# Layer 0's local attention two steps sooner, matmuls without use between its steps, and the last item's cross maxima together

**Profile.** The page is one execution under the profiler, slowest core; times in us unless marked ns, Lnnn a source line. Parts: engine busy times, 40 slices in busy tenths (PEclk is TensorE's granted clock), DMA queues, the critical chain, the costliest instruction groups (busy, mean ns, idle before and its releaser), DMA issues.

```text
span 1690.4 us, 29399 instructions
## 1 busy us (share of the span) xinstructions
PE 1370.9 (81%) x10426; PEld 616.9 (36%) x10550; DVE 1119.1 (66%) x4007; ACT 923.6 (55%) x1711; POOL 483.0 (29%) x643
## 2 busy tenths in 40 slices
PE   3564756776747899999999999999999999998856
PEld 3443545453323333333333333333333333333322
DVE  2457787875668777867667676767777777773231
ACT  0114454544531456566666666666666666676733
POOL 3153334332260305140414141414141413201010
PEclk9665565558867999999999999999999999999966
DMA  6241213103022403020212121212111121201010
GB/s 221 40 73 26 37 22 39 22 2 50 1 66 64 103 7 58 14 48 6 45 21 40 25 41 25 41 25 40 26 37 29 32 34 27 40 9 25 8 31 7
DMA packets 63843, 63.52 MB, mean 38 GB/s; under 512 B 25699, under 2 KB 58083, under 8 KB 62456
## 3 DMA queue, kind: packets, MB, share of 16 engines
q1 hardware_dynamic: 49344, 43.28, 14.0%
q0 software_dynamic: 13248, 14.08, 4.3%
q10 hardware_dynamic: 1104, 4.26, 0.7%
HBM read 15.67 MB, written 1.05 MB: 10 GB/s over the span
## 4 chain that ended last, share of the span: by engine, by line
PE 46%; DVE 12%; issue 9%; ACT 6%; POOL 3%; DMA 1%; SPq 1%; POOLq 0%; DVEq 0%; ACTq 0%
PE PS L1053 42%; DVE minus_max L1767 4%; PE PS L1113 4%; ACT probs L820 1%; ACT hidden L827 1%; DVE out_normed L1747 1%; DMA room<-room 1%; DVE stats L1735 1%; DVE ctx_keys_stacked L1764 1%; DVE cross_minus_max L1942 1%; ACT out_channels L808 1%; DVE x_state L1753 1%; POOL rstd L623 1%; POOL room L731 1%; POOL room L734 1%
## 5 line engine op out<-in xcount | busy, mean ns | idle before, releaser
L820 ACT ACTIVATE probs<-PS 128x512 f32<-128x512 f32 x768 | 449.9, 595 | 300.2 <-PE PS L1053 238.3
L1767 DVE TENSOR_REDUCE minus_max<-PS 128x1 f32<-128x512 f32 x512 | 347.4, 687 | 185.4 <-PE PS L1053 183.0
L1053 PE MATMUL PS<-probs,values 128*32 128x256 f32 (+1 forms) x4096 | 276.0, 368 | 0.1
L623 POOL TENSOR_TENSOR rstd<-ve,minus_half 128x4 f32<-128x4 f32 x48 | 49.3, 1026 | 725.4 <-DVE ve L1742 725.4
L1764 DVE CUSTOM_DVE_ANT_0 ctx_keys_stacked<-PS,self_bias 128x512 bf16<-128x512 f32 x256 | 171.7, 688 | 91.3 <-PE PS L1053 75.9
L1053 PE MATMUL PS<-room 128*128 128x512 bf16 (+1 forms) x381 | 140.3, 382 | 8.1 <-DVE minus_max L1767 2.6
L827 ACT ACTIVATE hidden<-PS 77x512 f32<-77x512 f32 x192 | 111.7, 591 | 54.4 <-PE PS L1053 54.3
L1053 PEld LDWEIGHTS PS<-probs,values 128*32 128x32 f32 (+1 forms) x4096 | 87.6, 121 | 141.1 <-issue 84.7
L1053 PE MATMUL PS<-out_channels,weights 128*128 128x512 f32 x184 | 104.9, 683 | 17.6 <-ACT out_channels L808 9.7
L1942 DVE TENSOR_REDUCE cross_minus_max<-PS 128x4 f32<-128x308 f32 x192 | 89.5, 472 | 32.2 <-PE PS L1053 28.8
L1053 PE MATMUL PS<-k_stacked,q_stacked 48*64 48x64 bf16 (+1 forms) x700 | 86.3, 279 | 29.6 <-DVE minus_max L1850 14.8
(11 more groups left out here) (214 smaller groups left out, 2405.5 us busy)
## 6 DMA issues: line engine op xcount, KB each, us to landing
room<-room SPq DMA_DIRECT2D x96, 64.0 KB
room<-qk_parts SPq DMA_DIRECT2D x144, 32.0 KB
k_stacked<-qk_parts POOLq DMA_DIRECT2D x144, 32.0 KB, 3.2
room<-qk_parts POOLq DMA_DIRECT2D x144, 32.0 KB, 3.4
weights<-in_wpack ACTq DMA_DIRECT2D x1, 3200.0 KB
q_stacked<-qk_parts SPq DMA_DIRECT2D x48, 64.0 KB
k_stacked<-qk_parts SPq DMA_DIRECT2D x48, 64.0 KB
room<-out_rows SPq DMA_DIRECT2D x48, 64.0 KB
```

The lines of the kernel that those rows point to most:

```text
L623: g.tensor_tensor(rstd_[:, :], ve_[:, :], mhalf[:, :], ALU.pow).then_inc(done, 1)
L820: a_.activation(GP[:, 4 * (grp % 2) + p % 4, :], PS[:, EXP_BANK["b_exp", u], :], ACT.Exp).then_inc(S["b_exp"], 1)
L1053: return t_.matmul(o, a, m, start=start, stop=stop, **kw)
L1767: v.tensor_reduce(mneg[:, t, 2 * j + i:2 * j + i + 1], PS[:, MAX_BANK["a_used", 64 * n + a], :], AX.X, ALU.max, negate=True).then_inc(S["a ...
```

**Starting point.**

- median of 3 runs: 1689.88 us (1686.31 to 1692.05)
- profiled execution: 1692.27 us, span 1690.4 us
- PE busy: 1370.9 us (81%)
- DVE busy: 1119.1 us (66%)
- ACT busy: 923.6 us (55%)
- POOL busy: 483.0 us (29%)
- mean granted TensorE clock: 0.877

**Task.**

```python
def _topk_cross_attn(h, ctx, w_q, b_q, w_kv, b_kv, w_co, b_co):
    ...
    scores = jnp.einsum('bqhd,bkhd->bhqk', q, k) / jnp.sqrt(jnp.float32(D)).astype(h.dtype)
    top_s, top_i = jax.lax.top_k(scores, TOPK)
    attn = jax.nn.softmax(top_s, axis=-1)
    v_bh = jnp.transpose(v, (0, 2, 1, 3))
    vg = jnp.take_along_axis(v_bh[:, :, None, :, :], top_i[..., None], axis=3)
    o = jnp.einsum('bhqk,bhqkd->bqhd', attn, vg).reshape(B, L, C)
    return o @ w_co + b_co
...
    x = _L0_xcond_ref(x, cond_1024, ctx_1024, ...)
    x = _L1_xcond_ref(x, cond_1024, ctx_1024, ...)
    x = _L2_xcond_ref(x, cond_1024, ctx_1024, ...)
    x = _L3_xcond_ref(x, cond_1024, ctx_1024, ...)
```

**Patch.** It does three things. The points of layer 0's local attention from Z_A to Z_V come up to two points sooner; Z_OUT and Z_NORM stay. In the slots 1 to 4 of layer 0, TensorE issues `kept_busy` at three places of a point: six matmuls of the identity with itself into the first scores bank, whose result nobody reads, at the points before TOP (slots 2 to 4), at the third and fourth point of the units 0 to 6, and at all points from unit 7 on; from TOP on it waits until the scores that were issued have been copied. In the last slot with cross maxima (s = N) the 16 units of the maxima stand at four points, four at each, and their transposes and row copies follow two points behind; the queue issues the copy of the max rows ahead of the store of the item before, and the first cross values of the last item wait for that item's state (c2_x).

```diff
--- before.py
+++ after.py
@@ -320,13 +320,21 @@
             n, a = (s + 1, p - A_FROM) if p >= A_FROM else (s, 64 - A_FROM + p)
             return (n, a) if item(n)[0] else (None, None)
 
+        def cross_at(s, p):
+
+            return [u for u in range(16) if (XA_LAST if s == N else XA_AT)[u] == p]
+
+        def cross_turn(s):
+
+            return XA_LAST[15] + 2 if s == N else XM_TURN
+
         MAX_BANK, MAX_FREED, held = {}, {}, {}
         for s in range(-1, N + 1):
             turn = 0
             for p in range(POINTS):
                 units = [("a_used", 64 * n + a) for n, a in (maxima_at(s, p),) if n is not None]
-                if item(s - 1)[0] and p in XA_AT:
-                    units.append(("xa_used", 16 * (s - 1) + XA_AT.index(p)))
+                if item(s - 1)[0]:
+                    units += [("xa_used", 16 * (s - 1) + u) for u in cross_at(s, p)]
                 for kind, u in units:
                     if item(s - 1)[0] and XA_AT[0] <= p <= XA_AT[-1]:
                         bank = (BANK_A[1], BANK_A[0], BANK_1)[turn % 3]
@@ -587,12 +595,14 @@
                     sp.wait_ge(S["zf_up_ps"], 4 * B)
                     zeros_and_ones(QS2, 0)
                     unroll(3)
+                if s == N:
+                    max_rows_in((QX, QX), mTx, S["xa_mT"], n1, S["xa_rows"])
                 if B * (NL - 2) <= s - 2 < N:
                     b = s - 2 - B * (NL - 2)
                     sp.wait_ge(S["c2_x"], 2 * (s - 1))
                     sp.dma_start(out[b].rearrange("(t p) c -> p t c", p=P), xs[:, T * b:T * b + T, :]).then_inc(
                         S["stored"], 16)
-                if item(n1)[0]:
+                if item(n1)[0] and s < N:
                     max_rows_in((QX, QX), mTx, S["xa_mT"], n1, S["xa_rows"])
                 if item(s + 2)[0]:
                     queries_in(s + 2, 0)
@@ -962,7 +972,7 @@
                         if 2 * n + half:
                             act.wait_ge(half_rows(1 - half), 32 * (n + half))
                         rows_out(mT, turn_bank(n, half), S["a_mTps"], 2 * n + half, S["a_mT"], 24)
-                if l1 and p == XM_TURN + 1:
+                if l1 and p == cross_turn(s) + 1:
                     rows_out(mTx, BANK_1, S["xa_mTps"], n1, S["xa_mT"])
                 if item(s)[0] and p == 3:
 
@@ -1189,6 +1199,8 @@
                 pe.wait_ge(S["xb_exp"], 16 * n + 4 * quad + 4)
                 if quad == 0:
                     pe.wait_ge(S["xb_kv"], 2 * n + 2)
+                    if n == N - 1:
+                        pe.wait_ge(S["c2_x"], 2 * n)
                     pe.wait_ge(S["v_in"], 2 * min(n + 3, N))
                 if quad == 2:
                     pe.wait_ge(S["xb_u"], 2 * n + 1)
@@ -1277,9 +1289,20 @@
                              start=u == 0, stop=u == 7, skip_group_check=True)
                 ins.then_inc(S["t_pv"], 1)
 
+            def kept_busy(s, p):
+
+                k, phase = divmod(p - TOP, 4)
+                if not 1 <= s <= B or (s == 1 and k < 0) or (0 <= k < 7 and phase < 2):
+                    return
+                if p >= TOP:
+                    pe.wait_ge(S["t_sx"], 8 * (s - 1) + min(k + 2, 8))
+                for r in range(KEPT):
+                    mm(PS[:, BANK_S[0], 0:P], identb[:, :], identb[:, :])
+
             def layer0_step(s, p):
 
                 c, e = s - 1, s - 2
+                kept_busy(s, p)
                 if s == 0 and p == 0:
                     prepared_rest()
                 if s == 0 and p in PREP_LATE:
@@ -1497,9 +1522,9 @@
                         pe.wait_ge(S["c1_h"], n1 + 1 + 2 * B)
                         mm(PS[:, BANK_1, :], w(f"cq{l1}"), H1[:, :]).then_inc(S["x_qps"], 1)
                 if l1:
-                    if p in XA_AT:
-                        cross_maxima(n1, XA_AT.index(p))
-                    if p == XM_TURN:
+                    for u in cross_at(s, p):
+                        cross_maxima(n1, u)
+                    if p == cross_turn(s):
                         parts_turned(m3x, BANK_1, S["xa_m"], n1, S["xa_mTps"])
                 if l2:
                     quad, k = divmod(p, 5)
@@ -1935,15 +1960,14 @@
                     if p == 17:
                         normed_out(b1, "c1", n1 + 2 * B, XN1, mv, rstd)
                 if l1:
-                    if p in XA_AT:
-                        u = XA_AT.index(p)
+                    for u in cross_at(s, p):
                         t, quarter = u // 4, u % 4
                         dve.wait_ge(S["xa_ready"], 16 * n1 + u + 1)
                         v.tensor_reduce(mnegx[:, t, 4 * quarter:4 * quarter + 4],
                                         PS[:, MAX_BANK["xa_used", 16 * n1 + u], 0:4 * NC].rearrange(
                                             "p (j n) -> p j n", n=NC), AX.X,
                                         ALU.max, negate=True).then_inc(S["xa_used"], 1)
-                    if p == XA_AT[15] + 1:
+                    if p == (XA_LAST if s == N else XA_AT)[15] + 1:
                         dve.wait_ge(S["xa_used"], 16 * n1 + 16)
                         maxima_parts(mnegx[:, :, :], m3x, S["xa_m"], n1)
                 if l2:
@@ -2016,14 +2040,15 @@
 Z2 = 6
 Z_TURN = 7
 Z_LAG = 1
-Z_A = (0, 2, 4, 6)
-Z_FRONT = (1, 2, 3, 10, 11)
-Z_MAX = (8, 9)
-Z_KPART = 12
-Z_QPART = 12
-Z_B = (12, 14, 16, 18)
-Z_PV = (19, 21, 23, 25)
-Z_V = 27
+KEPT = 6
+Z_A = (0, 1, 3, 4)
+Z_FRONT = (1, 2, 3, 8, 9)
+Z_MAX = (6, 7)
+Z_KPART = 10
+Z_QPART = 10
+Z_B = (10, 12, 14, 16)
+Z_PV = (17, 19, 21, 23)
+Z_V = 25
 Z_OUT = (27, 28, 30, 31, 32)
 Z_NORM = (33, 34, 35, 36, 37)
 FRONT_AT = 21
@@ -2035,6 +2060,7 @@
 M_PARTS = (44, 12)
 M_TURN = (47, 17)
 XA_AT = (35, 36, 37, 38, 39, 40, 41, 43, 45, 46, 49, 50, 52, 53, 54, 55)
+XA_LAST = tuple(35 + u // 4 for u in range(16))
 XM_TURN = 58
 FF_UP = (36, 37)
 BURST = 42
```

**Predicted.** In layer 0's ring of PE, ACT, DVE and POOL, DVE was taken to set the floor, with PE making it wait. Layer 0 and the tail summed to 1690 - 20 - 4 = 1666 us, range 1638 to 1700.

**Outcome.** The edit hardly moved the run time (+0.46%).

The changed kernel takes 1698.36 us (median of 10 runs, 1691.12 to 1707.79) against 1691.11 us before: a ratio of 1.0046, 95% interval 1.0028 to 1.0065. It is slower by 7 to 8 us (7.3 by the medians, 7.8 by the ratio), where 24 us less had been forecast. The profiled execution takes 1698.75 us, span 1696.9 us.

A forecast was written before the change was run, and what follows sets the result against it.

The forecast's parts named there:

- the clock would rise to about 0.85: Layer 0, slots 1 to 4: granted clock expected to go from 0.50 and 0.58 in two windows to about 0.85.
- 81 to 162 us of PE: Layer 0: PE time of the 1620 useless matmuls, 81 us at the higher clock level, 162 at the lower.
- 63 us less useful PE work: Layer 0, about 150 to 423 us: PE's 185 us of work would take 122 at the raised clock.
- the two points sooner: Layer 0's local attention: moving points sooner adds little, because the output and norm points stay put.
- 4 us in the tail: Last item's cross maxima put together end sooner, but about 9 us of feed-forward matmuls move behind them: 4 us less.
- the term for layer 0: Layer 0, slots 1 to 4: about 35 us gained, about 15 us given back, 20 us less.
- 35 us gained by faster useful work: Layer 0: of 63 us less PE work, only what DVE and ACT wait for counts, about 35 us.
- 15 us lost by matmuls ahead of needed work: Layer 0: useless matmuls standing ahead of needed work give back about 15 us.
- room for them (88 us): Layer 0: PE idles 88 of 273 us; the useless matmuls fall mainly where PE waits.
- strongest way to a slower kernel: Layer 0: clock stays at 0.56, 40 us of useless matmuls stay on the path: 1726 us; slower overall had 0.21.

**Why the prediction was wrong.**

**The main cause.** The change is slower because of the 1620 useless matmuls in layer 0. With them and the waits ahead of them taken out and all else kept, the kernel took 1684.08 us (ratio to before 0.9963, 0.9949 to 0.9978); with them it takes 1.0046 times the time of before. So together with their waits they cost 0.0083, or 14 us. Put alone into the kernel before they cost nearly the same: 1704.32 us, ratio 1.0081 (1.0060 to 1.0102). With only the waits kept the kernel took 1687.17 us (0.9978), so the matmuls themselves are about 11.5 us of it. The rest of the change gains 6 us.

**What was right.** The prediction said that the clock would rise to about 0.85: over the top-k part of slots 1 to 4 it rose from 0.65 to 0.88. It bounded the matmuls at 81 to 162 us of PE: they took 124 us. It expected 63 us less useful PE work of 185 us in a stretch that ends at 423 us. The top-k units of slot 4 run on to 487.7 us; over the whole stretch the useful work fell by 78 of 231 us, which is the same third. It expected little from the two points sooner: both remaining parts together gave 0.9963 and the tail alone 0.9975, so the moved points gave some 2 us, within the intervals. And it expected 4 us in the tail: the tail alone took 1685.75 us (0.9975, 0.9959 to 0.9990), by the ratio 4.2 us less. That part's mechanism was right in the main: in one profile the maxima's turn came 7.3 us sooner, and the feed-forward matmuls gave back all but 3.1 us. A further 1.4 us came behind the scores, at a higher clock (0.91 against 0.67 for 20 us), which the prediction had not counted; that part of the hit is luck. The measured 1698 us lie inside the range of 1638 to 1700 us, but on the side, slower, that had a chance of 0.21.

**The step that failed.** It is the term for layer 0, in which 35 us gained by faster useful work and 15 us lost by matmuls ahead of needed work made 20 us less. Measured, the two net to 14 us more; no run measured either of them by itself. The 35 us assumed that shorter PE work shortens the waits of DVE and ACT. But in the middle of a slot DVE sets a pace of 6.17 us a unit whatever PE's clock (measured at 0.5 as at 1.0), while PE and ACT wait for each other in a ring, a round of work in which each needs the other's last result, that takes 8.81 us a unit at the low clock without useless matmuls. So PE falls behind DVE, and DVE waits for it later in the slot. Up to 36 matmuls a unit stand in that ring, ahead of the transposes and of the next scores. PE's idle time was counted as room for them (88 us); but an idle stretch behind a wait for ACT is no room for matmuls that stand ahead of what ACT waits for. Here is the ring of the changed kernel in slot 2, PE's timeline, at the end of a stretch at the low clock:

```profile
263.90 1.08 PE L1063 MATMUL PS<-room,ctx_values_now 77*32 77x128 f32 x16 [1.70 <-ACT room L945]
264.90 1.93 PE L1063 MATMUL PS<-probs,values 64*32 64x64 f32 x64
266.77 2.74 PE L1063 MATMUL PS<-identb 128*128 128x128 bf16 x24
269.31 1.63 PE L1269 MATMUL PS<-ident,room 128*77 128x128 f32 x8
270.77 0.50 PE L1063 MATMUL PS<-identb 128*128 128x128 bf16 x6
271.20 1.10 PE L1063 MATMUL PS<-probs,values 64*32 64x64 f32 x64
272.23 0.51 PE L1063 MATMUL PS<-identb 128*128 128x128 bf16 x6
272.67 0.33 PE L1063 MATMUL PS<-ctx_keys_stacked,room 48*128 48x77 bf16 x8
274.70 0.64 PE L1063 MATMUL PS<-room,ctx_values_now 77*32 77x128 f32 x16 [1.70 <-ACT room L945]
```

It takes 10.8 us instead of 8.81, and the 1.70 us of idle time in it are still there: the 3.75 us of matmuls were not absorbed by it. That the ring grew by 2.0 us and not by all of them is mostly the higher clock in its second half: the transposes, products and scores behind the first 24 took 3.06 us there, against 4.37 in the ring without.

The slower ring reaches DVE. What DVE's last step of a unit (`match_replace`, L1919) writes goes into one of two buffers, which comes free when PE has transposed the unit before the last (L1269). For that DVE waits, once in slot 1 and once in slot 2:

```profile
178.89 0.09 DVE L1919 MATCH_VALUE_LOAD room<-top,room 128x8 f32 x1 [2.12 <-PE PS L1269]
...
270.97 0.09 DVE L1919 MATCH_VALUE_LOAD room<-top,room 128x8 f32 x1 [3.18 <-PE PS L1269]
```

These 5.3 us of waits are absent without the useless matmuls, and 0.8 us with half as many. DVE's units there took 9.52 and 10.59 us instead of 6.17 and 6.18. In slot 3, at a clock of 0.97, the same matmuls are half as long, and from first to last unit it took 56.1 us against 58.5 without them. In slots 1 and 2 (0.81 and 0.82) it took 68.2 and 68.9 against 64.1 and 66.7. This is not all of the 9.8 us by which the stretch is longer than without them. Slot 4 took 83.0 us against 81.1, at a clock that was 0.84 without them and 0.92 with them, so that there was little to win. The three pieces between the slots took 3.9 us more together, most of it ahead of slots 2 and 4. What sets the time in these pieces was not followed up.

**The other side.** The prediction's strongest way to a slower kernel was a clock that stays low. It gave 40 us more for that, by matmuls that stay on the path. The kernel is slower although the clock rose, over the stretch from 0.65 to 0.88. The matmuls did stay on the path, for 14 us more than the clock gave back, and the dearest slots are the two where the clock was lowest. And the price is not in proportion: with 810 instead of 1620 of them the kernel took 1689.95 us (0.9975, 0.9958 to 0.9992), no more than with the waits alone, while the second half of them costs 12 us. The wait of DVE that appears in full only with all of them, 5.3 against 0.8 us, is likely a part of that; the rest is open. The place counts as well: the same 810, put together ahead of a product in whose wait PE idles, gave 1695.74 us (1.0013, 0.9996 to 1.0030). There 18 of them take 1.18 us at the high clock and vanish in the idle time, and 2.10 us at the low one, where a unit's ring grew from 8.81 to 9.94 us.

**Read with the Trainium skill.** The Trainium skill, TensorE: Matmul & The Clock Gate, section "Wait — 56ns, not 53.3ns?", gives 107 ns from start to start of 128-column matmuls when the array is cold and 55.6 ns when it is warm. The traces agree on the difference: 18 useless matmuls in 2.10 and in 1.18 us differ by 0.051 us each.

**What to carry to other kernels.**

Matmuls that only hold the clock up can cost more than the clock gives back where they stand ahead of something another engine waits for, and each takes nearly twice as long when the clock is down all the same (here 18 in 2.10 us against 1.18); look at the ring they enter, not at PE's idle share, and try half the number first (here 810 cost nothing beyond their waits that could be measured, and 1620 cost 11.5 us). A higher granted clock is not a gain by itself: here PE's useful work shrank by a third and the stage grew. When a change has several parts, time each alone: the matmuls' loss of 14 us hid the tail's gain of 4.

**What the runs showed of the hardware.**

The granted clock doesn't follow PE's busy time alone. With 810 useless matmuls in one place of each unit, PE idled for 5.74 us up to 248.53 us, the clock fell to 0.50, and it stayed there through the next 30 us although PE was busy for 27.9 of them (windows of that run: stretch, its us, busy us and instructions of PE, PEld, DVE, ACT and POOL, clock, DMA share, GB/s):

```profile
250.00:260.00 10.00, 9.58 (x189) 7.87 (x187) 9.93 (x80) 5.63 (x13) 5.60 (x4) 0.50 0.13 27
260.00:270.00 10.00, 9.20 (x185) 7.72 (x180) 9.78 (x82) 4.40 (x13) 4.06 (x3) 0.50 0.58 68
270.00:280.00 10.00, 9.13 (x127) 7.80 (x122) 3.05 (x25) 4.59 (x14) 3.25 (x3) 0.50 0.55 70
```

The changed kernel, at the same place, idled for 3.43 us up to 248.17 us. Its clock fell as well (0.50 from 248 to 252), was back up at 260 us (0.93 from 260 to 264), and stood at 0.50 again in the next 4 us, in which PE was busy throughout:

```profile
256.00:260.00 4.00, 4.00 (x55) 3.87 (x56) 3.96 (x32) 1.37 (x3) 2.72 (x2) 0.50 0.22 53
260.00:264.00 4.00, 2.30 (x88) 1.86 (x89) 4.00 (x35) 1.98 (x3) 1.15 (x2) 0.93 0.58 68
264.00:268.00 4.00, 4.00 (x92) 3.41 (x93) 3.75 (x28) 1.09 (x5) 1.11 (x1) 0.50 0.59 68
```

In each unit of the first run's 30 us PE did 18 useless matmuls (2.10 us), products (1.08 us and two of 1.93 us or less), transposes (1.99 us) and scores (0.45 us). Why the clock stayed low was not tried. The Trainium skill, TensorE: Matmul & The Clock Gate, section "What's actually happening", says that "activity releases the throttle"; these rows show that a high busy share alone did not release it here.
